# L1Attn's state scans in pairs of 1024 columns, its query product on GpSimd, and constant products between TensorE's matmuls

## The edit

1. **Pairs on VectorE.** L1Attn's sixteen steps become eight pairs. One product of 2 x 8 x 63 columns takes the two spreads from banks 0 and 1, and one scan of 1024 columns does both steps. The work tiles are four pairs of neighbours (t4-5, t6-7, t14-15, t0-1), the decays are doubled in t12-13 by a copy on GpSimd, and the bonus term moves from t14 to t2. Banks are no longer rotated: the spread of pair p waits for the product of pair p - 1.
2. **The query product on GpSimd.** `pool_program` of L1Attn multiplies each scanned pair (128 x 1024) in place by the queries. TensorE's sums of pairs 2n, 2n + 1 wait for it.
3. **Constant products.** A table `WARM` names 213 places in TensorE's order, and in each a number of 1 to 14 extra matmuls (741 in all): a constant 128x128 matrix by the 128x128 identity, into a PSUM bank that `SPARE` says is free there. They wait for nothing and nothing waits for them.
4. **All tables of `RUNS` are new**, for every engine and the whole program.

```diff
-    WORK = ("t4", "t5", "t6", "t7", "t10", "t13", "t15", "t0")
-    BANKS = (0, 1, 3)
+    WORK = (4, 6, 14, 0)
...
-        for p in range(self.STEPS // 2 + 1):
-            if p < self.STEPS // 2:
-                eng.wait_ge(u.dve.sem, u.dve.at(f"kv{2 * p - 2}" if p else "bv"))
-                if p == 1:
-                    eng.wait_ge(u.act.sem, u.act.at("silu"))
-                self.pe_spread(eng, p)
-            if p in (2, 4, 6, 8):
-                yield
-                eng.wait_ge(u.dve.sem, u.dve.at(f"rt{2 * p - 1}"))
-                self.pe_key_sums(eng, p // 2 - 1)
-            yield
+        for p in range(self.STEPS // 2):
+            eng.wait_ge(u.dve.sem, u.dve.at(f"kv{p - 1}" if p else "bv"))
+            self.pe_spread(eng, p)
+            yield
+            if p in (3, 5, 7):
+                eng.wait_ge(u.gps.sem, u.gps.at(f"rt{p - 2}"))
+                self.pe_key_sums(eng, (p - 3) // 2)
                 yield
+        eng.wait_ge(u.gps.sem, u.gps.at("rt7"))
+        self.pe_key_sums(eng, 3)
...
-        for j in range(self.STEPS):
-            w = self.WORK[j % 8]
-            eng.wait_ge(u.pe.sem, u.pe.at(f"vb{j // 2}"))
-            if j >= 8:
-                eng.wait_ge(u.pe.sem, u.pe.at(f"os{j // 4 - 2}"))
-            eng.tensor_tensor(late(w), early("t9"), per_batch(k.psum[s][self.BANKS[j % 3]])[:, :, 0:T - 1], ALU.mult)\
-               .then_inc(u.dve.sem, u.dve.one(f"kv{j}"))
-            yield
-            eng.wait_ge(u.dve.sem, u.dve.at(f"kv{j}"))
-            eng.tensor_tensor_scan(k.b(w, s), k.b("t12", s), k.b(w, s), 0.0, ALU.mult, ALU.add)\
-               .then_inc(u.dve.sem, u.dve.one(f"scan{j}"))
-            yield
-            eng.wait_ge(u.dve.sem, u.dve.at(f"scan{j}"))
-            eng.tensor_tensor(k.b(w, s), k.b(w, s), k.b("t3", s), ALU.mult).then_inc(u.dve.sem, u.dve.one(f"rt{j}"))
+        for p in range(self.STEPS // 2):
+            w = k.wide(s, self.WORK[p % 4], 2)
+            eng.wait_ge(u.pe.sem, u.pe.at(f"vb{p}"))
+            if p >= 4:
+                eng.wait_ge(u.pe.sem, u.pe.at(f"os{p // 2 - 2}"))
+            eng.tensor_tensor(step(w)[:, :, :, 1:T], early("t9").unsqueeze(1).broadcast_to([128, 2, NB, T - 1]),
+                              step(k.banks[s][:, 0:2 * G])[:, :, :, 0:T - 1], ALU.mult).then_inc(u.dve.sem, u.dve.one(f"kv{p}"))
+            yield
+            eng.wait_ge(u.dve.sem, u.dve.at(f"kv{p}"))
+            if p == 0:
+                eng.wait_ge(u.gps.sem, u.gps.at("decay"))
+            eng.tensor_tensor_scan(w, k.wide(s, 12, 2), w, 0.0, ALU.mult, ALU.add)\
+               .then_inc(u.dve.sem, u.dve.one(f"scan{p}"))
             yield
...
+    def pool_program(self, eng):
+        k, u, s = self.k, self, self.s
+        eng.wait_ge(u.act.sem, u.act.at("wd"))
+        eng.wait_ge(u.dve.sem, u.dve.at("zeros"))
+        eng.tensor_copy(k.b("t13", s), k.b("t12", s)).then_inc(u.gps.sem, u.gps.one("decay"))
+        yield
+        for p in range(self.STEPS // 2):
+            w = k.wide(s, self.WORK[p % 4], 2).rearrange("p (o n) -> p o n", o=2)
+            eng.wait_ge(u.dve.sem, u.dve.at(f"scan{p}"))
+            eng.tensor_tensor(w, w, k.b("t3", s).unsqueeze(1).broadcast_to([128, 2, G]), ALU.mult)\
+               .then_inc(u.gps.sem, u.gps.one(f"rt{p}"))
+            yield
...
-    pool="11431222431222431222332211")
+    pool="1171283322111198342211118118332211117128332211")
...
+def keep_warm(eng, k, spare):
...
+    def between(done):
+        number, s = at.get(sum(done), (0, 0))
+        for _ in range(number):
+            bank = k.psum[s][int(spare[s][done[s]])]
+            eng.matmul(bank[:, 0:128], k.const("centre"), k.const("ident"), start=True, stop=True)
```

More of the change, by code:

```diff
@@ L1 @@
+import itertools
 from contextlib import ExitStack
@@ L2153, in __init__ @@
         self.dve = self.steps("l1a_dve", [*Norm.DVE, "delta", "delta0", "lerp"] + [f"{a}{j}" for j in range(5) for a in ("m", "in")]
-                              + ["zeros", "rbk", "clear", "bv"] + [f"{a}{j}" for j in n for a in ("kv", "scan", "rt")]
+                              + ["zeros", "rbk", "clear", "bv"] + [f"{a}{p}" for p in n for a in ("kv", "scan")]
                               + ["o", "gn", "gnw", "gated", "x"])
+        self.gps = self.steps("l1a_gps", ["decay"] + [f"rt{p}" for p in n])
         self.norm = Norm(core, self)
@@ L2174, in pe_spread @@
             rows = slice(64 * half, 64 * half + 64)
-            mm = eng.matmul(k.psum[s][self.BANKS[j % 3]][:], k.const("vrep", rows)[:, at:at + 128], k.b("t8", s, rows),
+            mm = eng.matmul(k.psum[s][half][:], k.const("vrep", rows)[:, at:at + 128], k.b("t8", s, rows),
                             start=True, stop=True, tile_position=(64 * half, 0))
@@ L2343, in dve_program @@
         eng.wait_ge(u.pe.sem, u.pe.at("bonus"))
[L2344 to L2345 removed]
+        for j in self.WORK:
+            ins = eng.memset(per_batch(k.wide(s, j, 2))[:, :, 0:1], 0.0)
         ins.then_inc(u.dve.sem, u.dve.one("clear"))
+        yield
         eng.wait_ge(u.act.sem, u.act.at("vs"))
[L2348 removed]
+        eng.tensor_tensor(k.b("t2", s), k.b("t8", s), k.psum[s][0][:], ALU.mult).then_inc(u.dve.sem, u.dve.one("bv"))
@@ L2364, in dve_program @@
             yield
         eng.wait_ge(u.pe.sem, u.pe.at("os3"))
-        eng.tensor_tensor(k.b("t6", s), k.b("t14", s), k.psum[s][2][:], ALU.add).then_inc(u.dve.sem, u.dve.one("o"))
+        eng.tensor_tensor(k.b("t6", s), k.b("t2", s), k.psum[s][2][:], ALU.add).then_inc(u.dve.sem, u.dve.one("o"))
         yield
@@ L2901, in alternate @@
+def alternate(streams, runs, between=None):
+    done = [0, 0]
     for n, run in enumerate(runs.replace("\n", "")):
         for _ in range(int(run, 36)):
+            if between:
+                between(done)
             next(streams[n % 2])
+            done[n % 2] += 1
     for program in streams:
         assert next(program, None) is None
+def keep_warm(eng, k, spare):
+    places = [[int(d, 36) for d in WARM[j:j + 3]] for j in range(0, len(WARM), 3)]
+    ahead = itertools.accumulate(p[0] for p in places)
+    at = {n: p[1:] for n, p in zip(ahead, places) if p[1]}
+    def between(done):
[3 more added lines that the diff above has]
+            eng.matmul(bank[:, 0:128], k.const("centre"), k.const("ident"), start=True, stop=True)
+    return between
@@ L2946, in stream @@
                 yield from program(u)
-        both = lambda eng, name, program: alternate([stream(eng, s, program) for s in S], RUNS[name])
+        both = lambda eng, name, program, between=None: alternate([stream(eng, s, program) for s in S], RUNS[name], between)
+        spare = ["".join(u.SPARE for u in jobs[s]) for s in S]
         with nc.Block() as block:
```

100 lines of the change are left out of this document (59 added, 41 removed).

## The program it belongs to

```python
def step(S, xs):
    r_t, k_t, v_t, w_t = xs
    o_t = jnp.einsum('bhk,bhkv->bhv', r_t, S) + jnp.sum(r_t * bonus * k_t, -1, keepdims=True) * v_t
    S = S * w_t[..., None] + k_t[..., None] * v_t[..., None, :]
    return (S, o_t)
```

## Baseline

| | |
|---|---|
| median of 3 runs | 2939.68 us (2911.62 to 2943.35) |
| the profiled execution, its own time | 2927.06 us |
| its span, first to last instruction | 2925.2 us |
| TensorE busy, share of the span | 2573.2 us, 88% |
| VectorE | 1672.5 us, 57% |
| ScalarE | 1253.2 us, 43% |
| GpSimd | 143.6 us, 5% |
| TensorE's mean granted clock | 0.900 of full speed |
| HBM traffic | 19 GB/s over the span |

### Profiler output for the unedited kernel

The page is one execution under the profiler, slowest core; times in us unless marked ns, Lnnn a source line. Parts: engine busy times, 40 slices in busy tenths (PEclk is TensorE's granted clock), DMA queues, the critical chain, the costliest instruction groups (busy, mean ns, idle before and its releaser), DMA issues.

```text
span 2925.2 us, 51422 instructions
## 1 busy us (share of the span) xinstructions
PE 2573.2 (88%) x21914; PEld 1483.6 (51%) x21914; DVE 1672.5 (57%) x3598; ACT 1253.2 (43%) x2062; POOL 143.6 (5%) x116
## 2 busy tenths in 40 slices
PE   5997789999998878999999787899999987799998
PEld 2654255555654434555566343455555642455655
DVE  3437855555635676454554667646465368655465
ACT  3353344453444424444434342445443443445442
POOL 0000010000000001010000010100000001100010
PEclk9998779999998878978999887899999987869998
DMA  5001000001000100000100010000010010000000
GB/s 200 2 1 65 4 6 7 1 10 68 11 5 1 65 5 5 7 1 15 62 14 1 1 65 5 6 6 6 10 63 14 1 65 1 1 2 1 1 1 8
DMA packets 16708, 59.42 MB, mean 20 GB/s; under 512 B 9568, under 2 KB 9696, under 8 KB 15072
## 3 DMA queue, kind: packets, MB, share of 16 engines
q1 hardware_dynamic: 16336, 53.85, 5.1%
q10 hardware_dynamic: 144, 2.28, 0.2%
HBM read 54.02 MB, written 2.10 MB: 19 GB/s over the span
## 4 chain that ended last, share of the span: by engine, by line
PE 71%; DVE 17%; ACT 8%; issue 2%; POOL 1%; DVEq 0%; ACTq 0%
PE psum L2426 11%; PE psum L2437 5%; PE psum L229 3%; DVE tmp L2359 3%; PE psum L235 3%; PE psum L524 2%; PE psum L546 2%; PE psum L1482 2%; PE psum L1437 2%; PE psum L507 2%; DVE tmp L2486 2%; PE psum L1854 2%; PE psum L1469 2%; PE psum L486 2%; PE psum L888 2%
## 5 line engine op out<-in xcount | busy, mean ns | idle before, releaser
L2426 PE MATMUL psum<-h,moe_weights 128*128 128x512 f32 x768 | 366.3, 615 | 25.6 <-DVE tmp L2486 19.8
L2426 PEld LDWEIGHTS psum<-h,moe_weights 128*128 128x128 f32 x768 | 139.4, 194 | 178.2 <-issue 132.7
L2392 DVE SCALAR_TENSOR_TENSOR tmp<-psum,tmp 128x128 f32<-128x128 f32 x448 | 125.7, 343 | 172.3 <-PE psum L2437 158.1
L2437 PEld LDWEIGHTS psum<-moe_weights,tmp 128*128 128x128 f32 x1536 | 179.5, 192 | 22.8 <-issue 21.0
L2437 PE MATMUL psum<-moe_weights,tmp 128*128 128x128 f32 x1536 | 183.5, 276 | 0.2
L2486 DVE TENSOR_TENSOR tmp<-tmp,psum 128x1536 f32<-128x1536 f32 x64 | 112.2, 1754 | 99.1 <-PE psum L2426 98.9
L2359 DVE TENSOR_TENSOR_SCAN tmp<-tmp 128x512 f32<-128x512 f32 x128 | 156.2, 1221 | 2.6
L258 ACT ACTIVATE tmp<-psum 128x512 f32<-128x512 f32 x104 | 61.9, 595 | 217.1 <-PE psum L229 216.9
L200 ACT ACT_TABLE_LOAD x105 | 134.7, 1283 | 20.2 <-PEq L2950 18.4
L235 PE MATMUL psum<-tmp,consts 128*128 128x512 f32 x208 | 116.4, 650 | 20.1 <-ACT tmp L258 19.9
L2175 PE MATMUL psum<-tmp,consts 64*128 64x512 f32 x256 | 88.8, 754 | 41.7 <-DVE tmp L2355 37.5
(11 more groups left out here) (367 smaller groups left out, 4942.4 us busy)
## 6 DMA issues: line engine op xcount, KB each, us to landing
moe_weights<-moe_d SPq DMA_DIRECT2D x4, 4612.0 KB, 13.5
moe_weights<-moe_d SPq DMA_DIRECT2D x4, 4120.0 KB, 12.8
weights<-weights_d SPq DMA_DIRECT2D x1, 2243.0 KB, 19.3
weights<-weights_d ACTq DMA_DIRECT2D x1, 2228.0 KB, 13.2
tmp<-x_t SPq DMA_DIRECT2D x8, 256.0 KB, 3.4
c<-ctx_t SPq DMA_DIRECT2D x8, 256.0 KB, 3.1
ctok<-ctx_tok SPq DMA_DIRECT2D x8, 256.0 KB, 2.7
fill<-mask SPq DMA_DIRECT2D x32, 64.0 KB, 2.8
```

The costliest lines, as they stand in the source:

```text
L2426: mm = eng.matmul(k.psum[s][c][:], k.weight("l2f_w1" if name == "u" else "l2f_w3")[:, at:at + 128], k.b("h", s), start=True, stop=True)
L2437: mm = eng.matmul(k.psum[s][3][:, t * 128:(t + 1) * 128], k.b(f"t{9 + c}", s)[:, t * 128:(t + 1) * 128], k.weight("l2f_w2")[:, at:at + 128 ...
```

## Measured

Faster: a run takes 3.6% less time than it did.

| | before | changed |
|---|---|---|
| median of the runs of one comparison (four each) | 2934.14 us | 2826.93 us (2817.10 to 2834.41) |
| ratio, 95% interval | 1 | 0.9644 [0.9575, 0.9712] |
| span of the profiled execution | 2925.2 us | 2831.7 us |
| mean granted clock of TensorE | 0.900 | 0.962 |

The change makes the kernel 3.6% faster; 2814 was predicted, with 2760 to 2870 as the forecast's own range. Lines have moved: the scan is now L2386, the pair's product L2380, the query product L2414, the spread L2198, the sums L2206, the constant products L2971.

What follows compares the result with a forecast made beforehand. TensorE, partly at half clock, was taken as the path over most of the program, VectorE in the L1Attn stretches. 2927 - 52 (steps) - 90 (clock) + 29 (constant products) = 2814 us, range 2760 to 2870.

Steps and rivals of the forecast that it cites:

- Term 1: L1Attn steps as pairs: stretches of 84 us a turn instead of 116, less 19 of uncovered work, gaining 52 us.
- Exclusion: In L1Attn, VectorE's scan and GpSimd's query product block each other, so a pair costs 4.4 us rather than 3.37.
- a sign of being wrong: L1Attn stretches over 100 us a turn would show the forecast wrong.
- 4 x 19: TensorE work losing its cover in the old L1Attn stretches and moving where TensorE is the path: 19 us a turn.
- Term 2: Outside L1Attn, 402 us at half clock; full clock would return 183 us, half taken: 90, bounds 55 and 146.
- Term 3: Price of constant products: a quarter of 115 us for the 514 outside L1Attn, 29 us; the 227 inside cost nothing.
- Costed at nothing: GpSimd's decay copy, the single pair of banks for spreads, and the reordering of other parts: no time charged.
- No exclusion: L1Attn scans share with GpSimd, stretches 73 us a turn, most of the clock back: 2716 us; chance 0.18.
- Products not hidden: Constant products in TensorE's queue miss the gaps and cost 115 to 230 us, with 190 giving 3005; chance 0.15.
- Misfit by reordering: Fixed engine orders make waits elsewhere, 20 us a turn more, a third of the clock back: 2924 us; chance 0.15.
- The prediction's 47.8 us: One stretch outside L1Attn, before the change, wholly at clock 0.50 with TensorE 99% busy; there the lost clock is the path.

Runs made afterwards that it cites:

- the 514 alone: Changed kernel keeping only the 514 constant products outside the L1Attn stretches, the 227 inside removed: 2833.95 us, 0.9714 of the kernel before.
- none: Changed kernel without any of the 741 constant products, order, pairs and GpSimd product kept: 2954.82 us, 1.0141 of the kernel before.
- the second 514: Changed kernel with the constant products outside the L1Attn stretches doubled, 1028 instead of 514: 2898.38 us, 0.9885 of the kernel before.

## Looking back

### Why the prediction was right, and where it was not

Faster, and 13 us from the forecast. The clock in the rest, bought by constant products at a price below what it gives back, was predicted and is shown. The gain from the steps was predicted and isn't there. Against the profiled run's own 2833.5 the forecast is 19 us off: a step term 35 us too large, a clock term 23 too small and a price 6 too small. That the first two nearly cancel is luck.

**Term 1 (predicted 84 us a turn, a gain of 52).** Exclusion in the direction that no row of before showed is confirmed, by the record of the scan and by the decays in PSUM. Two sizes were off. The query product takes 2.36 us, not 2.0, and lies above the upper bound of 2.2, which was twice the mean at 512 columns. A pair is then 272.01 - 267.67 = 4.34 us from scan to scan, and 275.55 - 270.96 = 4.59 from query product to query product, where 4.4 was predicted. And a turn takes 92.8 us on average instead of 84, and 102.8 in the second, over the 100 that the prediction itself named as a sign of being wrong. The stretches gave 92.6 instead of 128 us, and less the 76 us by which the rest grew beyond its clock, the term brought 17 us instead of 52. This is the step that failed by most: it asked for a stretch full of query products and scans end to end, and left out the pieces in which VectorE waits (371.1 - 342.2 = 29 us) and those in which other two-input operations wait for GpSimd. The 76 hit the predicted 4 x 19 by luck: the work that lost its cover is 56 us, since the work left in a double stretch is 53 us of TensorE's time at full clock and not 48, and the other 19 are idle time. As a part of the change by itself the term brought nothing: with 87 us more at half clock, order and pairs lose 1.4%.

**Term 2 (half of the clock's 183 us, 90).** Against before, the time at half clock fell by 402 - 155 = 247 us, worth 113. That is 61% instead of half, inside the bounds of 55 and 146. What the prediction did not see is that the new order would lose clock first: it has 489 us at half clock without products, so these bring back 152.

**Term 3 (a quarter of 115, 29).** Measured 34 to 35, by two differences: to the 514 alone, and from none to all, (489 - 155) x 0.91 / 2 = 152 less the 116.7 by which the rest fell. A product costs what was assumed, by its neighbours: ten between two spreads of turn 0 take 2.50 us and the next eight 2.05, 0.225 each more. The charge of nothing for the 227 inside L1Attn held.

**Costed at nothing.** The reordering of the other parts was put at nothing. The balance above leaves 19 us of idle time for it and for waits that moved along. The single pair of banks shows as TensorE's largest wait (L2198 for L2380, 25.0 us in 25 waits), 37.5 before, inside stretches where VectorE is the path.

**The sum by the profile.** -92.6 + 57 + 19 - 113 + 35 = -94.6, and the span went down by 93.5. The terms are estimates from the same windows, so that they close is a check of the sums and not of the causes.

**The rivals.** No exclusion: fell by the scan's record; its 73 us a turn were not reached with the decays in PSUM either (348.2 / 4 = 87), as the second turn stays at 104 and the other VectorE work still waits for GpSimd. Products not hidden: in good part true of the second 514, not of the first. Misfit by reordering: 19 us of idle time at most and, without products, 40 of clock, where it was priced at 80; the products took the clock's part back. The pairs in the old order, at 1.6% slower, show how large a misfit can be.

### What to carry to other kernels

Where an engine with a two-level clock stands still in many pieces of a few tenths of a microsecond, look at its granted clock before its idle time: here constant products costing about 34 us brought back some 160, while the shortening of the part that looked worst, with the order that goes with it, lost 1.4% by itself. Their order and places matter: 741 brought some 5 points in the new order, 649 at places taken from one trace 1.7% in the old one. Find the amount by trying it without, at one and at two times the number. And before work goes from VectorE to GpSimd, list every operation with two SBUF inputs that will stand beside it, the smallest too, and what waits for them.

### What was not expected of the hardware

- A VectorE operation of 32 columns with both inputs in SBUF took up to 2.35 us instead of 0.19 beside a GpSimd product of 1024 columns, which takes 2.34 there. It waits for the whole of the other instruction; the earlier trace rows had shown 0.75 beside products of 512 columns.
- A scan has a small fixed part: 2.28 us for 1024 columns, 1.22 for 512. GpSimd's product shows none, 2.36 for 1024 against 1.10 for 512.
- In the kernel with pairs in the old order TensorE ran 41.7 us at half clock while it was busy for 40.3 of them, behind waits of 2.65 and 2.22 us. In the kernel before the same matmuls, behind waits of 4.32 and 2.58, ran at a clock of 0.94. The prediction's 47.8 us are the same picture.
